# An attention layer with a distance penalty, rebuilt as one pipeline over 32 heads

**Profile.** The page is one execution under the profiler, slowest core; times in us unless marked ns, Lnnn a source line. Parts: engine busy times, 40 slices in busy tenths (PEclk is TensorE's granted clock), DMA queues, the critical chain, the costliest instruction groups (busy, mean ns, idle before and its releaser), DMA issues. The chain is left out here.

```text
span 2890.2 us, 40305 instructions
## 1 busy us (share of the span) xinstructions
PE 2170.7 (75%) x12852; PEld 1277.6 (44%) x12852; DVE 1889.9 (65%) x4599; ACT 1323.8 (46%) x2515; POOL 440.2 (15%) x528
## 2 busy tenths in 40 slices
PE   1693573588899857448999998899999746783867
PEld 1352451233333225325555554455555434662656
DVE  2674536777888623647777774777777677476837
ACT  1302321267777722326666664565666434351534
POOL 1001132012111123331111110111111130002000
PEclk9896685599999968659999999999999968896989
DMA  4002013101010001000000000000000000200030
GB/s 70 8 0 95 9 50 98 34 26 33 24 35 24 13 13 57 12 15 3 6 4 4 6 3 9 8 5 6 4 5 3 1 8 1 85 11 1 1 95 15
DMA packets 80844, 64.81 MB, mean 22 GB/s; under 512 B 20927, under 2 KB 72127, under 8 KB 80415
## 3 DMA queue, kind: packets, MB, share of 16 engines
q1 hardware_dynamic: 78174, 57.57, 7.5%
q0 software_dynamic: 2496, 5.13, 0.6%
HBM read 47.42 MB, written 13.93 MB: 21 GB/s over the span
## 5 line engine op out<-in xcount | busy, mean ns | idle before, releaser
L1767 ACT ACTIVATE mix_h_weights<-mix_h_weights,mix_h_neg_max 128x1024 f32<-128x1024 f32 x256 | 294.3, 1149 | 350.0 <-DVE mix_h_neg_max L1829 349.9
L1342 ACT ACTIVATE mix_a_e<-mix_a_p_e 128x512 f32<-128x512 f32 (+3 forms) x768 | 329.7, 498 | 182.8 <-PE mix_a_p_e L1293 178.4
L1824 DVE CUSTOM_DVE_ANT_0 mix_h_weights<-mix_h_p_s,mix_h_bias 128x512 f32<-128x512 f32 x512 | 343.3, 672 | 0.4
L1370 DVE TENSOR_REDUCE mix_a_part_max<-mix_a_p_s 128x2 f32<-128x1024 f32 (+1 forms) x256 | 286.5, 1155 | 57.0 <-PE mix_a_p_s L1275 34.9
L1706 PE MATMUL mix_h_p_t<-ident,mix_h_weights 128*128 128x128 f32 x2048 | 269.1, 274 | 45.3 <-ACT mix_h_turned L1775 42.4
L1706 PEld LDWEIGHTS mix_h_p_t<-ident,mix_h_weights 128*128 128x128 f32 x2048 | 228.7, 141 | 117.2 <-ACT mix_h_weights L1767 59.4
L1718 PE MATMUL mix_h_p_y<-mix_h_turned,mix_h_vals 128*64 128x512 f32 x1024 | 274.9, 617 | 0.0
L1696 PE MATMUL mix_h_p_s<-mix_h_k,mix_h_q 128*128 128x512 f32 x512 | 247.2, 483 | 8.0 <-DVE mix_h_k L1812 6.8
L1293 PE MATMUL mix_a_p_e<-mix_a_q,mix_a_k 50*128 50x512 bf16 (+3 forms) x768 | 203.5, 340 | 29.4 <-DMA mix_a_q<-mix_a_max_rows 14.7
L1697 PE MATMUL mix_h_p_s<-mix_h_k,mix_h_q 128*128 128x512 f32 x512 | 204.0, 398 | 0.0
L1269 PE MATMUL mix_a_p_s<-mix_a_k,mix_a_q 48*128 48x512 bf16 (+3 forms) x768 | 158.0, 348 | 57.1 <-DMA mix_a_k<-mix_k 41.2
(11 more groups left out here) (611 smaller groups left out, 4137.0 us busy)
## 6 DMA issues: line engine op xcount, KB each, us to landing
ffn_raw<-in_L_ffn_W_dram SPq DMA_DIRECT2D x8, 512.0 KB, 7.0
mix_k<-mix_proj_split_parts SPq DMA_DIRECT2D x12, 256.0 KB, 3.3
mix_a_q<-mix_q SPq DMA_DIRECT2D x32, 96.0 KB
mix_a_k<-mix_k SPq DMA_DIRECT2D x32, 96.0 KB
moe_b<-in_L_ffn_b_dram SPq DMA_DIRECT2D x1, 2048.0 KB, 9.3
mix_a_q<-mix_q SPq DMA_DIRECT2D x32, 64.0 KB
mix_a_k<-mix_k SPq DMA_DIRECT2D x32, 64.0 KB
mix_h_wo<-in_L_attn_Wo_dram SPq DMA_DIRECT2D x64, 32.0 KB, 2.0
```

The lines of the kernel that those rows point to most:

```text
L1342: act.activation(e[:, (m * NG + n) % 3, j % 2 * 2 + j // 2, 0:w], p_e[at % 3][:, 0:w], ACT.Exp).then_inc(e_done, 1)
L1370: ins = dve.tensor_reduce(part_max[:, :, pair, at], slot[:, :, 0:w], AX, ALU.max, negate=True)
L1767: act.activation(weights[t % 2][:, :], weights[t % 2][:, :], ACT.Exp, bias=neg_max[:, t:t + 1], accum_out=sums[k][:, t:t + 1]).then_inc(x_ ...
L1824: dve.tensor_tensor_reduce(weights[t % 2][:, c * CH:(c + 1) * CH], p_s[c][:, :], bias[k % 2][:, at:at + CH], 1.0, -3.0e38, ALU.add, ALU.ma ...
```

**Old kernel.**

- time, median of 3 runs: 2886.22 us
- profiled execution, its own time: 2891.91 us
- span of the profile: 2890.2 us
- TensorE matmul busy: 2170.7 us (75%)
- VectorE (DVE) busy: 1889.9 us (65%)
- ScalarE (ACT) busy: 1323.8 us (46%)
- GpSimd (POOL) busy: 440.2 us (15%)
- mean granted TensorE clock: 0.884 of full speed

**Reference program.**

```python
def _L2_attn_ref(x, ln_gamma, ln_beta, Wq, Wk, Wv, Wo):
    xn = layer_norm(x, ln_gamma, ln_beta)
    q, k, v = heads(xn @ Wq), heads(xn @ Wk), heads(xn @ Wv)
    att = jnp.einsum('bhid,bhjd->bhij', q, k) / DIM_HEAD ** 0.5
    att = att + alibi_bias(S, N_HEADS)[None]      # -slope[h] * |i - j|
    p = jax.nn.softmax(att, axis=-1)
    out = jnp.einsum('bhij,bhjd->bhid', p, v)
    return out.transpose(0, 2, 1, 3).reshape(B, S, INNER) @ Wo
```

**Modification.** All 32 heads run in one stage with no loop, and the two batches follow each other in it. The scores of a tile go into one PSUM tile of 1024 columns (two of these in turn). The scores are negated (the projection of the queries is scaled by -1/8) and the bias is positive, so that VectorE adds the bias and takes the minimum of all 1024 columns in one operation, which is the negative maximum that the exponential needs. There are three buffers of weights, and a tile is turned two tiles after its scores. The values are made in the same stage: 8 matmuls before the first head and 24 more, one in each of the heads 1 to 24, through the PSUM bank `p_x` that the projections and the outputs now use too. `p_y` is one bank, used by both halves in turn. The weights times the values come in groups of two pairs, in every second tile, and projections and outputs in the tiles between. The table of distances is made by the same engines at the start of the stage, the slope is a constant in the instruction, and the head's values are read where they lie.

```diff
-        for b in range(BATCH):
-            with Stage(nc, f"mix2_{b}") as S:
-                V = S.sb("V", [P, AH, TPB, AD])
-                head_values(nc, C, I, f"mix2_v{b}", b, xnT, V)
-                alibi_heads(nc, C, I, f"mix2_h{b}", b, xnT, V, dist, slopes, X)
+        alibi_heads(nc, C, I, xnT, X)
...
-        weights = [S.sb(f"weights{k}", [P, SEQ]) for k in range(2)]
+        weights = [S.sb(f"weights{k}", [P, SEQ]) for k in range(3)]
-        p_p = S.ps("p_p", [P, CH])
-        p_s = [S.ps(f"p_s{k}", [P, CH]) for k in range(2)]
-        p_y = [S.ps(f"p_y{c}", [P, CH]) for c in range(2)]
+        p_s = [S.ps(f"p_s{k}", [P, SEQ]) for k in range(2)]
+        p_y = S.ps("p_y", [P, CH])
...
+                def values(n):
+                    at = n // TPB // 2 * SEQ + n % TPB * P
+                    col = n // TPB % 2 * CH
+                    wait(pe, v_loaded, 16)
+                    wait(pe, v_stored, n)
+                    pe.matmul(p_x[:, :], xnT[:, at:at + P], Wv[:, col:col + CH], start=True, stop=True).then_inc(v_ready, 1)
+
+                def scores(u, t):
+                    if t == 0:
+                        wait(pe, low_done, u * 2 + 2)
+                    wait(pe, s_read, u * TPB + t - 1)
+                    slot = p_s[t % 2]
+                    queries = slice(t * P, (t + 1) * P)
+                    for part, (k, stop) in enumerate(((k1, False), (k2, True))):
+                        for c in range(2):
+                            keys = slice(c * CH, (c + 1) * CH)
+                            mm = pe.matmul(slot[:, keys], q1[u % 2][:, queries], k[u % 2][:, keys], start=(part == 0), stop=stop,
+                                           skip_group_check=True)
+                    mm.then_inc(s_ready, 1)
...
+                for u in range(HEADS + 1):          # TensorE
+                    for s in range(TPB):
+                        if u < HEADS:
+                            scores(u, s)
+                        back = u * TPB + s - 2
+                        if 0 <= back < HEADS * TPB:
+                            turn(back // TPB, back % TPB)
+                        if s == 0 and u:
+                            times_values(u - 1, 0, (2, 3))
+                        elif s == 1 and u:
+                            output(u - 1, 0)
+                        elif s == 2:
+                            if u:
+                                times_values(u - 1, 1, (0, 1))
+                            if 1 <= u <= 3 * HC:
+                                wait(pe, o_added, (u - 1) * 2 + 1)
+                                values(TPB + u - 1)
+                        elif s == 3 and u + 1 < HEADS:
+                            project(u + 1, 0)
+                        elif s == 4 and u:
+                            times_values(u - 1, 1, (2, 3))
+                        elif s == 5 and u + 1 < HEADS:
+                            project(u + 1, 1)
+                        elif s == 6 and u < HEADS:
+                            times_values(u, 0, (0, 1))
+                        elif s == 7 and u:
+                            output(u - 1, 1)
...
+                for u in range(HEADS + 1):          # ScalarE
+                    for s in range(TPB):
+                        back = u * TPB + s - 2
+                        if 0 <= back < HEADS * TPB:
+                            store_turned(back // TPB, back % TPB)
+                        if u < HEADS:
+                            exp_tile(u, s)
+                        if s == 0 and u:
+                            copy_result(u - 1, 0)
+                        elif s == 2 and 1 <= u <= 3 * HC:
+                            store_values(TPB + u - 1)
+                        elif s == 3 and u + 1 < HEADS:
+                            high_parts(u + 1, 0)
...
-                    dve.tensor_copy(start[:, g:g + 1], zero[:, :])
-                    at = DIST0 - t * P + c * CH
-                    dve.tensor_tensor_reduce(weights[t % 2][:, c * CH:(c + 1) * CH], p_s[c][:, :],
-                                             bias[k % 2][:, at:at + CH], 1.0, -3.0e38, ALU.add, ALU.max,
-                                             half_max[:, t, c:c + 1]).then_inc(s_read, 1)
-                    if c == 1:
-                        wait(dve, s_read, u * NS + g + 1)
-                        dve.tensor_reduce(neg_max[:, t:t + 1], half_max[:, t, :], AX, ALU.max, negate=True
-                                          ).then_inc(max_done, 1)
+                def minimum(u, t):
+                    g = u * TPB + t
+                    if t == 0:
+                        wait(dve, bias_ready, u + 1)
+                    wait(dve, t_ready, (g - 2) * 2)
+                    wait(dve, x_done, g - 3)
+                    wait(dve, s_ready, g + 1)
+                    at = DIST0 - t * P
+                    dve.tensor_tensor_reduce(weights[g % 3][:, :], p_s[t % 2][:, :], bias[u % 2][:, at:at + SEQ], 1.0, 3.0e38,
+                                             ALU.add, ALU.min, neg_max[:, g % 4:g % 4 + 1]).then_inc(s_read, 1)
...
+                for u in range(HEADS + 1):          # VectorE
+                    for s in range(TPB):
+                        if u < HEADS:
+                            minimum(u, s)
+                        back = u * TPB + s - 2
+                        if 0 <= back < HEADS * TPB:
+                            store_turned(back // TPB, back % TPB)
+                        if s == 1 and u:
+                            add_output(u - 1, 0)
+                        elif s == 3 and u + 1 < HEADS:
+                            low_parts(u + 1, 0)
+                        elif s == 5 and u + 1 < HEADS:
+                            low_parts(u + 1, 1)
+                        elif s == 7 and u:
+                            add_output(u - 1, 1)
```

More of the change, by code:

```diff
@@ L1487 @@
 DIST0 = SEQ - P
+HEADS = BATCH * AH
+HC = CH // AD
 def alibi_attention_mixer(nc, C, I, X, xn, xnT):
     with Stage(nc, "mix2") as M:
[L1493 to L1513, removed]
@@ L1532, in _ @@
             def _(sp):
[L1533 to L1584, removed]
-        q1 = [S.sb(f"q1_{k}", [P, SEQ], F32R) for k in range(2)]
-        k1 = [S.sb(f"k1_{k}", [P, SEQ], F32R) for k in range(2)]
-        k2 = [S.sb(f"k2_{k}", [P, SEQ], F32R) for k in range(2)]
[L1588 to L1594, removed]
-        weights = [S.sb(f"weights{k}", [P, SEQ]) for k in range(2)]
-        turned = [S.sb(f"turned{c}", [P, TPB, CH]) for c in range(2)]
-        y = [S.sb(f"y{c}", [P, CH]) for c in range(2)]
-        p_p = S.ps("p_p", [P, CH])
-        p_s = [S.ps(f"p_s{k}", [P, CH]) for k in range(2)]
-        p_t = [S.ps(f"p_t{k}", [P, CH]) for k in range(2)]
-        p_y = [S.ps(f"p_y{c}", [P, CH]) for c in range(2)]
[L1602 to L1641, removed]
@@ L1645, in fetch @@
                         sp.dma_start(wo[k][cols, :], I["L2_attn_Wo"][head, :]).then_inc(loaded[k], 16)
[L1647 to L1654, removed]
+                fetch(0)
+                sp.dma_start(Wv[:, :], I["L2_attn_Wv"]).then_inc(v_loaded, 16)
+                for u in range(1, 3):
+                    fetch(u)
@@ L1656, in _ @@
+                for u in range(3, HEADS):
+                    wait(sp, o_added, (u - 3) * 2)
+                    fetch(u)
             @block.gpsimd
             def _(pool):
[L1658 to L1668, removed]
@@ L1678, in _, with project @@
+                pool.iota(steps[:, :], pattern=[[-1, DIST0 + SEQ]], base=DIST0, channel_multiplier=1).then_inc(made, 1)
+                pool.wait_ge(signed, 3)
+                for u in range(HEADS):
+                    prepare(u)
             @block.tensor
             def _(pe):
-                def project(u, k, c):
+                def project(u, c):
                     if c == 0:
-                        wait(pe, loaded[k], (u - k) * (64 // SLOTS) + 64)
+                        wait(pe, loaded[u % SLOTS], (u // SLOTS + 1) * 64)
@@ L1685, in project @@
                     wait(pe, low_done, u * 2 + c)
-                    at = b * SEQ + c * CH
-                    pe.matmul(p_p[:, :], wqk[k][:, :], xnT[:, at:at + CH], start=True, stop=True).then_inc(p_ready, 1)
-                def scores(u, k, g):
-                    t, c = g // 2, g % 2
-                    if g == 0:
+                    wait(pe, o_added, (u - 2) * 2 + 1)
+                    if u:
+                        wait(pe, v_stored, min(TPB * 4, TPB + u - 1))
+                    at = u // AH * SEQ + c * CH
@@ L1723, in output @@
-                def output(u, k, c):
+                    for part, (k, stop) in enumerate(((k1, False), (k2, True))):
[4 more added lines that the diff above has]
+                    mm.then_inc(s_ready, 1)
+                def turn(u, t):
+                    g = u * TPB + t
+                    wait(pe, x_done, g + 1)
+                    wait(pe, t_first, g)
+                    for j in range(TPB):
+                        if j == TPC:
```

(81 more changed lines are left out.)

196 lines of the change are left out of this document (75 added, 121 removed).

**Estimate beforehand.** TensorE was taken to bound the heads: 925 us for heads plus 21 us for value matmuls makes 946 against 980 us, 34 us less; the start gives some 6 us more. Forecast 2846 us, range 2812 to 2878.

**Effect.** Run time went down by 2.5%.

The changed kernel takes 2811.81 us (median of four runs, 2809.97 to 2812.68), against 2884.47 us for the kernel before on the same chip: a ratio of 0.9748, with a 95% interval of 0.9735 to 0.976, or 72.7 us less. It is faster, as was forecast, and lies 0.2 us beyond the edge of the range (2812 to 2878).

What follows compares the result with a forecast made beforehand.

Steps and rivals of the forecast that it cites:

- The boundary: Between the two batches in the kernel before: about 30 us of the 980 us of score readings, which merging can remove.
- The head: Each of 32 heads in the changed kernel: an estimated 28.9 us, against 29.7 us before, 925 us in all.
- The bound behind it, 28.3 us: TensorE's time per head without waits: four pairs of two tiles with one projection or output, 7.07 us each.
- the change leaves TensorE's matmuls as they are: In the heads: TensorE's matmuls stay unchanged, so only its stalls and the boundary between the batches can go.
- That TensorE bounds the heads, and VectorE's small operations are off the path: Steady heads: TensorE busy 151.60 of 160 us, VectorE 121.23; VectorE's removed helpers, 70.3 and 39.6 us, mostly off the path.
- The in-order hold at the low parts: In the heads: low parts wait for three ScalarE copies behind an exponential, delaying a turned tile's store; 28.9 against 28.3 us.
- 0.9 us for a value matmul inside: Inside the heads: 24 value matmuls at about 0.9 us each add 21 us.
- the sign: Whole kernel: faster by over 0.2% at 0.85, within 0.2% at 0.05, slower by over 0.2% at 0.10.
- The 6 us at the start: Ahead of the heads: 8 value matmuls instead of 16 and no table stage ahead save some 6 us.
- The rival, that the coarser schedule stalls TensorE by 2.5 us a head: In the heads: shared bank and in-order waits make the stage 1007 us, the kernel near 2907 us; slower given 0.10.

**Why the prediction was right in direction and wrong in size.**

**The outcome and its cause.** The kernel went from 2884.5 to 2811.8 us, 72.7 us less, where 40 us less had been forecast (2846 us). By the traces the time between the first and the last reading of scores fell by 65.4 us (979.3 to 913.9 us, starts of the first operation of each tile), and the way to the first reading by 7.3 us. The 65.4 us are, to a few tenths: 44.2 us at the boundary between the batches, where the readings stood still for 51.4 us and now for 2.8 us (the two heads around it took 75.47 and 25.37 us, and would take 28.33 each); 35.8 us in the 28 other full heads, which went from 29.6 us on average to 28.33; 6.2 us in the first and the last head; less 20.6 us for 24 value matmuls, 0.86 us each, that moved into the heads. With only the batches run apart again the kernel took 2848.0 us, 33 us more by the ratios. So the main causes are two. The boundary between the batches is gone, by the traces the largest part. And the heads are shorter, which in this order needs both of two parts: with a tile turned one tile after its scores again a head takes 30.14 us (the kernel 2881.3 us, 65 us more), and with two readings of 512 columns in place of one of 1024 it takes 29.67 us (2858.2 us, 44 us more). Without either, a head is no shorter than the 29.6 us before.

**The boundary was taken for 30 us; this is the term that failed most.** Those 30 us were the edges of a stretch that had been chosen by hand. The readings stop at 1768 us and begin again at 1819 us, 51.4 us, and the first head after the boundary is short, because it has nothing of a head before it to do; taken together the boundary cost 44.2 us more than two full heads. That is 14 us of the miss. The error was hidden because the rest was divided by 32 full heads, although the first, the last and the head after the boundary are not full: the quotient, 29.7 us a head, came out right by luck (29.6). Those shorter first and last heads add another 6 us that had no term.

**The head was taken for 28.9 us and came out at 28.33;** 25.6 us forecast over the heads (0.8 us in each of 32) became 35.8 us, 10 us of the miss. The bound behind it, 28.3 us as the least that TensorE needs (four times two tiles that were read as free of waits, 7.07 us), agrees with the measured head to 0.03 us, and is wrong all the same: with two VectorE operations, the low parts of a projection, moved one tile later, a head takes 26.18 us, with TensorE busy for 160.00 of 160 us. Of the 2.1 us between the bounds, some 0.7 us were waiting. In the second of those two tiles the transposes start 0.43 us after the start of the last score matmul, and in a tile just ahead 0.23 us after it; the profile names no engine for these 0.2 us, but the pair was counted four times:

```profile
1455.45 0.40 PE L1697 MATMUL mix_h_p_s<-mix_h_k,mix_h_q 128*128 128x512 f32 x1
1455.68 1.04 PE L1706 MATMUL mix_h_p_t<-ident,mix_h_weights 128*128 128x128 f32 x8
...
1463.21 0.40 PE L1697 MATMUL mix_h_p_s<-mix_h_k,mix_h_q 128*128 128x512 f32 x1
1463.64 1.06 PE L1706 MATMUL mix_h_p_t<-ident,mix_h_weights 128*128 128x128 f32 x8
```

The kernel before, with a tile turned two tiles after its scores and its order moved to fit, takes 27.6 us a head with TensorE busy for 160.00 of 160 us too. The other 1.4 us therefore come with what else the change did to TensorE's order and tiles: the step "the change leaves TensorE's matmuls as they are" holds for their number and not for their time. The weights times values in groups of two pairs make 0.6 us of it by their starts, 7.5 against 8.1 us a head; the rest was not traced to a cause. A pair of tiles in one order bounds that order, not the work.

**That TensorE bounds the heads, and VectorE's small operations are off the path**, was read from shares, 151.60 of 160 us against 121.23. It misled. A busy share of 95% hid that 3.4 us of 29.6 could go without one matmul less. The Trainium skill ("Perfetto Trace Analysis", section "Identifying the Most-Contended Engine") says that matmul busy time is not a good measure of how close TensorE is to its limit; the trace agrees, with heads of 27.6 and of 26.18 us both at 160.00 of 160 us. And VectorE's shorter reading did count in the changed kernel: with the two readings of 512 columns alone put back it took 44 us more, TensorE's wait for VectorE's stores of turned tiles rising from 53.2 to 93.0 us. With the low parts also moved, the two readings cost 6.5 us, and nothing in the heads. The claim is true of an order in which VectorE isn't held, and false of the one that was forecast.

**The in-order hold at the low parts** was foreseen (a projection's low parts, on VectorE, wait behind an exponential and three copies of ScalarE, and hold back VectorE's store of a turned tile, for which TensorE waits), but priced at 0.6 us a head. It cost 28.33 - 26.18 = 2.15 us a head, 68 us in all: moving two operations of VectorE by one tile gave 2743.8 us. In the forecast most of it was hidden in the bound, which was too high by about as much; the two errors cancelled, so that the head came out near by luck.

**What held:** 0.9 us for a value matmul inside (0.86), and the sign. The 6 us at the start came out as 7.3, but not for the reason given, 8 value matmuls in place of 16: from the first of them to the end of the last store the 8 took 22.4 us (1262.0 to 1284.4 us), one after the other through one bank at a granted clock of 0.50, and the 16 of the kernel before 17.3 us (1270.1 to 1287.4 us). The gain lies around them, where the first head's projections, the fetch of the weights and the table of distances now run in one stage. The rival, that the coarser schedule stalls TensorE by 2.5 us a head, named a real loss, 2.15 us; but TensorE's 28.3 us, to which it was to be added, were 26.18.

**Not settled:** what the single parts are worth depends on the order they stand in. Undone alone, the merged batches, the one reading and the two tiles of distance cost 33, 44 and 65 us, more than the 72.7 us in all, since the hold at the low parts makes reading and distance worth more: without it they cost 6.5 and 46 us. In the kernel before, the distance with an order to fit gave 64 us, and that order with one tile of distance was not run. No split of the 35.8 us of the heads among the parts is claimed.

**What to carry to other kernels.**

Price a pipeline across engines by its order: put an operation that waits for another engine one tile behind the work it waits for, and ahead of it whatever a third engine needs; here that move, without one instruction less, was worth 68 us, nearly as much as the whole rebuild. When the distance between two steps is raised, what follows them has to move with it, or the wait only changes place (186 us slower in one run, 64 us faster with the order moved). A boundary between stages is measured from the last steady operation to the first one of the next stage, never from a stretch chosen by eye, and a bound on an engine from a trace holds for the order in that trace.

**What the runs showed of the hardware that was not expected.**

GpSimd took longer over the slope as a constant than as a column: the bias table (128x1920 f32) took 3398 ns as a product of two tensors with the slope broadcast in the kernel before, and 5049 ns in the changed kernel as an operation with the slope as a constant in the instruction, also at the start of the stage, where it ran ahead of the heads. It stayed off the path here: no reading of scores waited for it.

A head in which the loop turned took about 1.7 us longer, but writing the loop out made most of the other heads 0.2 us longer, and the time stayed at 2890 us; what lengthened them is open.

Where TensorE waited 1.8 to 2.5 us twice a head, ahead of the weights times values (132.8 us in 64 waits, in the kernel before with two tiles of distance and its order not moved), it went with a granted clock of 0.94 in that stretch, against 1.00 in the steady heads of all the other kernels. Behind many of these waits the matmuls took nearly twice as long (2.08 against 1.12 us for a projection, granted clock 0.50 just behind it, which is 1.2 GHz), but not behind all: after a wait of 2.41 us an output took 1.16 us, as at the full clock. The length of the wait alone does not tell the two apart.
